# Splitting the softmax normalisation of an attention kernel in two, one head apart

**Profile.** The page is one execution under the profiler, slowest core; times in us unless marked ns, Lnnn a source line. Parts: engine busy times, 40 slices in busy tenths (PEclk is TensorE's granted clock), DMA queues, the critical chain, the costliest instruction groups (busy, mean ns, idle before and its releaser), DMA issues.

```text
span 5442.9 us, 53403 instructions; the slowest of 8 cores (5411.5 to 5442.9 us)
## 1 busy us (share of the span) xinstructions
PE 4157.3 (76%) x15040; PEld 1525.7 (28%) x15040; DVE 1970.4 (36%) x3364; ACT 1606.6 (30%) x2501; POOL 182.2 (3%) x341
## 2 busy tenths in 40 slices
PE   3458777775898988888634877777769988889884
PEld 2321111111333333333223311111113433334331
DVE  1303333332333525435322133333323245253554
ACT  3322333331332323324133233333313233232330
POOL 0011111110000000000000000000000000000000
PEclk9976555555999999999855855555569999999997
DMA  1255444442234333343211100000013343333332
GB/s 48 43 99 97 85 85 85 88 85 77 100 118 164 142 132 139 123 148 143 97 58 31 31 16 0 0 0 0 0 47 125 127 158 148 128 140 141 130 143 77
DMA packets 97344, 490.23 MB, mean 90 GB/s; under 512 B 12000, under 2 KB 12032, under 8 KB 55088
## 3 DMA queue, kind: packets, MB, share of 16 engines
q1 hardware_dynamic: 59680, 385.93, 19.1%
q0 software_dynamic: 37392, 100.89, 10.4%
HBM read 486.81 MB, written 58.72 MB: 100 GB/s over the span
## 4 chain that ended last, share of the span: by engine, by line
PE 64%; DMA 14%; DVE 13%; issue 5%; ACT 4%; DVEq 0%; SPq 0%; POOL 0%; ACTq 0%; POOLq 0%
PE ps L938 26%; PE psOT L581 9%; DMA w1r<-scrW 8%; PE ps L1002 8%; DVE rrow L592 8%; PE psS L664 7%; PE psBC L596 4%; PE psOT L625 2%; DMA castslot<-w 2%; PE psA_r L328 2%; PE psA_tr L308 1%; PE psC L516 1%; PE psC L468 1%; DMA rowsl<-rows 1%; ACT arena L254 1%
## 5 line engine op out<-in xcount | busy, mean ns | idle before, releaser
L938 PE MATMUL ps<-xnT,w1r 128*128 128x512 bf16 x8192 | 1848.5, 386 | 232.6 <-DMA w1r<-scrW 184.6
L938 PEld LDWEIGHTS ps<-xnT,w1r 128*128 128x128 bf16 x8192 | 796.2, 99 | 1282.1 <-issue 392.1
L947 ACT ACTIVATE gbuf<-ps,b_sb 128x512 bf16<-128x512 f32 x1024 | 701.5, 687 | 1357.3 <-PE ps L938 1094.9
L673 ACT ACTIVATE etb<-psS 128x1024 bf16<-128x1024 f32 x512 | 523.7, 1024 | 1140.6 <-PE psS L664 1139.5
L592 DVE RECIPROCAL rrow<-psOT 1x512 f32<-1x512 f32 x128 | 429.0, 3351 | 785.1 <-PE psOT L581 785.1
L581 PE MATMUL psOT<-etb,v 128*65 128x512 bf16 x1024 | 531.1, 621 | 0.0
L596 PE MATMUL psBC<-rrow,ones_f 1*64 1x512 f32 x256 | 244.0, 1054 | 365.1 <-DVE rrow L592 365.1
L664 PE MATMUL psS<-qT,kT 64*128 64x512 bf16 x1024 | 514.4, 603 | 4.0 <-DVE v L526 2.0
L1002 PE MATMUL ps<-wor,interT 128*128 128x512 bf16 x2048 | 444.3, 379 | 9.2 <-ACT gbuf L947 7.9
L956 DVE TENSOR_TENSOR sel<-gbuf,mbc 128x512 bf16<-128x512 bf16 x256 | 108.8, 425 | 828.7 <-ACT gbuf L947 828.5
L308 PE MATMUL psA_tr<-eye_f,arena 128*128 128x128 f32 x256 | 97.9, 444 | 328.5 <-DVE arena L293 292.5
(11 more groups left out here) (101 smaller groups left out, 2469.5 us busy)
## 6 DMA issues: line engine op xcount, KB each, us to landing
w1r<-scrW SPq DMA_DIRECT2D x256, 1024.0 KB, 7.6
wor<-scrWo SPq DMA_DIRECT2D x64, 1024.0 KB, 5.0
castslot<-w POOLq DMA_DIRECT2D x128, 256.0 KB, 5.0
scrW<-castslot POOLq DMA_DIRECT2D x128, 256.0 KB, 3.2
arena<-x SPq DMA_DIRECT2D x16, 1024.0 KB, 5.8
arena<-x SPq DMA_DIRECT2D x32, 512.0 KB, 6.3
out<-arena SPq DMA_DIRECT2D x32, 512.0 KB, 2.9
castslot<-wo POOLq DMA_DIRECT2D x32, 256.0 KB, 5.0
```

The costliest lines, as they stand in the source:

```text
L673: E.emit("scalar", lambda s, par_=spar, pair_=pair, eo=eoff: s.activation(etb_t[:, eo + pair_ * 1024:eo + (pair_ + 1) * 1024], ps_s[par_][ ...
L938: t_.matmul(ps8[:, gp_ * 512:(gp_ + 1) * 512], w1r[:, sl_, cc_ * 512 + ic_ * 128:cc_ * 512 + (ic_ + 1) * 128], xnT[:, cc_, 8 + tb_ * 512:8 ...
L947: E.emit("scalar", lambda s, e_=e, icg_=icg, gp_=gpar: s.activation(gbuf[:, icg_ % 2, e_, :], ps8[:, gp_ * 512:(gp_ + 1) * 512], AF.Gelu, ...
```

**Starting point.**

| | before |
|---|---|
| time, median of 3 runs | 5570.57 us (5436.67 to 5728.93) |
| time of the profiled execution | 5444.59 us |
| its span | 5442.9 us |
| TensorE busy | 4157.3 us, 76% |
| VectorE busy | 1970.4 us, 36% |
| ScalarE busy | 1606.6 us, 30% |
| mean granted TensorE clock, all 8 cores | 0.784 to 0.787 |
| reciprocals (L592) | 128, mean 3351 ns |
| TensorE idle before the broadcasts (L596) | 365.1 us, ended by the reciprocal |

**Reference program.**

```python
xn = _layernorm(x)                       # x: 16 x 2048 x 1024
# attention: 16 heads of 64, keys and values from a strided conv (1024 keys)
q = xn @ q_w.T + q_b
k = xd @ k_w.T + k_b ; v = xd @ v_w.T + v_b
att = jnp.einsum('bhnd,bhmd->bhnm', q, k) * scale
att = jax.nn.softmax(att, axis=-1)
out = jnp.einsum('bhnm,bhmd->bhnd', att, v)
out = out @ out_w.T + out_b
# feed-forward: 4 experts, 1024 to 4096 to 1024, one chosen for each row
x = x + out + ffn(xn)
```

**Change tried.** The normalisation is cut in two functions. sigma_recip takes the reciprocal of a head as soon as its products with v are emitted; sigma_rest (broadcast, copy, multiply) is emitted one head later, behind the next head's reciprocal. The reciprocals alternate between two rows, the second of them in the arena. The output projection follows the sigma_rest of head 15, so it too is emitted one head later, when head 0 of the next block already has its products with v in a slot.

```diff
-        rrow = rrow_t[0:1, :]
+        rrows = [rrow_t[0:1, :], ar_fa[0:1, 0:512]]
...
-            def emit_sigma(pend):
-                nonlocal m_rc, m_rcbc, m_otp_free
+            m_recip = {}
+            m_bcpar = [0, 0]
+
+            def sigma_recip(pend):
                 (pqb, ph_), pr = pend
+                sl = (pqb * NH + ph_) % 2
+                E.emit("vector", lambda v, r_=pr, sl_=sl: v.reciprocal(
+                    rrows[sl_], ring[r_][64:65, :]),
+                    waits=[(sT, m_ot[(pqb, ph_)]), (sT, m_bcpar[sl])], incs=[(sV, 1)])
+                m_recip[(pqb, ph_)] = sV.n
+
+            def sigma_rest(pend):
+                nonlocal m_rcbc, m_otp_free
+                (pqb, ph_), pr = pend
+                sl = (pqb * NH + ph_) % 2
                 hp2, hh2 = ph_ // 2, ph_ % 2
-                E.emit("vector", lambda v, r_=pr: v.reciprocal(
-                    rrow, ring[r_][64:65, :]),
-                    waits=[(sT, m_ot[(pqb, ph_)]), (sV, m_rc)], incs=[(sV, 1)])
-                mrr = sV.n
-                E.emit("tensor", lambda t_: t_.matmul(
-                    ps_bc[0:64, :], ones_f[0:1, 0:64], rrow,
+                E.emit("tensor", lambda t_, sl_=sl: t_.matmul(
+                    ps_bc[0:64, :], ones_f[0:1, 0:64], rrows[sl_],
                     start=True, stop=True),
-                    waits=[(sV, mrr), (sV, m_rcbc)], incs=[(sT, 1)])
+                    waits=[(sV, m_recip[(pqb, ph_)]), (sV, m_rcbc)], incs=[(sT, 1)])
                 mbc = sT.n
+                m_bcpar[sl] = mbc
                 E.emit("vector", lambda v: v.tensor_copy(rcbc, ps_bc[0:64, :]),
-                       waits=[(sT, mbc)], incs=[(sV, 1)])
-                m_rcbc = sV.n
+                       waits=[(sT, mbc), (sV, m_rcbc)], incs=[(sV, 1)])
+                mrcp = sV.n
                 E.emit("vector", lambda v, a=hp2, b2=hh2, r_=pr: v.tensor_tensor(
                     otp[64 * b2:64 * (b2 + 1), a, :], ring[r_][0:64, :], rcbc,
                     op=ALU.mult),
-                    waits=[(sV, m_rcbc), (sT, m_otp_free)], incs=[(sV, 1)])
+                    waits=[(sV, mrcp), (sT, m_otp_free)], incs=[(sV, 1)])
                 m_otevac[(pqb, ph_)] = sV.n
                 m_ring[pr] = (sV, sV.n)
-                m_rc = sV.n
+                m_rcbc = sV.n
...
                     if pend is not None:
-                        emit_sigma(pend)
-                        if pend[0][1] == NH - 1:
-                            pend_proj = pend[0][0]
-                    if pend_proj is not None:
-                        emit_outproj(pend_proj)
-                        pend_proj = None
+                        sigma_recip(pend)
+                    if pend2 is not None:
+                        sigma_rest(pend2)
+                        if pend2[0][1] == NH - 1:
+                            emit_outproj(pend2[0][0])
+                    pend2 = pend
                     pend = ((qb, h), take_slot())
             for pair in range(NKC // 2):
                 emit_ot_pair(pend, pair)
-            emit_sigma(pend)
+            sigma_recip(pend)
+            sigma_rest(pend2)
+            sigma_rest(pend)
             emit_outproj(NQB - 1)
```

More of the change, by code:

```diff
@@ L641, in phaseC @@
             pend = None
-            pend_proj = None
+            pend2 = None
             npair = [0]
```

**Outcome.** Change in run time: -7.2%.

| | before | after |
|---|---|---|
| executions compared | 5436.67 to 5446.92 us | 5042.49 to 5060.61 us |
| profiled execution | 5444.59 us | 5043.61 us |
| span of core 4 | 5442.9 us | 5035.0 us |
| mean granted clock, all 8 cores | 0.784 to 0.787 | 0.854 to 0.856 |

The changed kernel takes 0.928 of the time, 95% interval 0.927 to 0.930: about 7.2% less, some 390 us. The medians of all ten runs (5601.06 and 5052.64 us) don't give that ratio: in some executions of either kernel a whole die (cores 0 to 3, or 4 to 7) has a lower clock, and the comparisons here leave that execution, or that die, out.

What follows compares the result with a forecast made beforehand. Attention was taken as bound by each head's TensorE, VectorE, TensorE chain, 12.56 us a head. From 5443 us, 38 in the first element and 180 in the second came off, 5225 us; predicted 5220, range 5015 to 5290.

Steps and rivals of the forecast that it cites:

- The waits: In attention, TensorE's 2.81 us idle per head during VectorE's reciprocal goes, nothing replacing it: 180 us per batch element.
- The first element: GpSimd's weight casts go on until 1269.3 us and the next stage waits for them, so this element gives 38 us.
- The clock: Open term in attention: whether TensorE's products stay at 0.50 or hold 1.00 between projections, worth another 200 us.
- The likeliest case: Attention products stay at 0.50, 1.2 GHz, a head taking 9.75 us; 5220 us predicted.
- the 2.4 GHz case: Products hold 1.00 between projections, 5.5 us a head in 48 second-element heads: another 200 us, 5020 us; three in ten.
- Slower: TensorE waits for copy and multiply behind the next reciprocal: 13.9 us a head, 87 us more, 5530 us; chance 0.02.

**Why the prediction was right and wrong.**

The kernel got faster by 7.2% because two things happened to TensorE in the attention of the second batch element, of nearly equal size: 172 us of waits for reciprocals went, and with them gone the clock stayed at 2.4 GHz through three of its four blocks (a block is 16 heads over 512 queries, with the output projection behind it), which is another 193 us. Sum 365 us; the first element added only 34.

**The waits.** It was predicted that a head's 2.81 us of waiting goes, since VectorE needs only 4.7 us per head, 180 us in the second element. Right, if a little high: the idle time there fell by 172 us, and no slot, row or copy became a new wait inside a block. What remained stands at the ends of the blocks, 2 to 4 us ahead of each projection and 1.9 and 3.9 us ahead of the last two broadcasts.

**The first element.** It was predicted that the weight casts of GpSimd, which end near 1273 us, cap its gain at 38 us. Right: it was 33.8 us, with TensorE idle for 358 us ahead of the next stage. In a run with the casts issued in another order one core's casts ended 28 us sooner, its next stage began 29 us sooner and it was done 29 us sooner; over the four cores of its die it was 24 us for the casts and 20 us for the span.

**The clock.** This is the step that failed. The likeliest case was put at 5220 us, with the clock at half, and the 2.4 GHz case at 5020 with a chance of three in ten, on the argument that gapless attention products at 0.50 don't lift the clock. The observation was true and is now seen over 100 us without a gap; the inference from it was not. Products that don't raise the clock did hold it once something else had raised it. Behind a projection the same products ran at 1.00 to the end of the block, and a head took 5.34 us instead of 9.71 (5.5 had been estimated); in three blocks that gave 193 us, where 200 had been priced. Runs show it from both sides: one added wait of 3.7 us behind each projection cost 197 us, while the same kind of wait ahead of the projection, in which the clock rises again, cost about 7 in all; and 36 unread products, 24 ahead of block 1 and 12 in its first head, made that block fast too and the kernel some 73 us shorter. With the waits left in the kernel before but filled with 13 unread products each, four cores of the profiled execution took 5116 to 5137 us instead of 5412 to 5443, and the fastest execution 5209 us: a good part of the gain without removing one wait. The measured 5042 to 5061 us lay inside the range of 5015 to 5290 only since the other case had been allowed for.

The Trainium skill says in "TensorE: Matmul & The Clock Gate", Part 1: The HAM clock gate, that "the default state is throttled, and activity releases the throttle". The traces agree for the projection, ahead of which a pair of scores takes 1.03 us and behind which it takes 0.60, and for the fall after 3.71 us of idle time. They limit it for the attention products: in block 1 they kept TensorE busy for 100.00 us out of 100 at 0.50. By that sentence alone gapless work would have lifted block 1 as well, by an estimate from 16 heads at 5.34 instead of 9.71 us some 70 us less than the changed kernel took; that it does not was measured.

**Slower.** It was named as the strongest other way that TensorE might wait for copies queued behind the next reciprocal, 13.9 us a head. It did not: at 5.34 us a head no such wait appears in a block; one of 3.9 us stands at the end of the element, where two heads are normalised back to back. At 4.7 us a head VectorE has only some 0.6 us left, though; that more work on it than that would bring such a wait is an estimate and was not tried.

**What to carry to other kernels.**

Price a wait of TensorE not only by its idle time but by the clock of what follows it: ask what raises the clock, and how long it then runs before the next idle stretch. In this kernel a wait just before the dense 128x128 products of a projection was cheap (about 7 us for three); the same wait just behind them cost the whole stretch up to the next projection (197 us for three). And when a stage with work of another queue beside it gets shorter, look up when that queue is done before counting the gain: here 336 of 370 us turned into waiting for casts.

**What the runs showed of the hardware.**

Which level the clock stood at depended on what had run before, and on the kind of product. Products of 64 rows by 128 columns and of 128 rows by 65 columns, 512 wide, kept 1.00 for a whole block of some 85 us and never left 0.50 in stretches of 100 us without a gap. Products of 128 by 128 lifted it within a projection, and once within 13 of them that took 4.28 us. Waits of 3.24 us and 3.71 us between attention products were each followed by 0.50; waits of 0.34 us mostly were not, but one fall came with no longer wait near it. Whether it is the rows, the columns or the broadcasts between them that makes the difference was not taken apart. In the profiled execution of the changed kernel all eight cores ran at 1.00 from 3300 to 3360 us and at 0.50 from 3140 to 3240 us.
